# Two passes over x rebuilt: sums of raw x shared among four engines, an offset check on ScalarE, and two depthwise taps on TensorE

## The chip, the cores and the metric

The kernel runs on one core of a Trainium2 chip. The metric is the device time of one execution in microseconds (us). Five instruction streams run beside each other and meet only at semaphores: PE (TensorE; PEld is its weight loads), DVE (VectorE), ACT (ScalarE), POOL (GpSimd) and SP (SyncE, which issues most DMAs).

## The reference, cut to what matters

x has the shape (4, 128, 128, 128): images, channels, rows h, columns w. Two residual blocks follow each other, each behind a group norm over groups of four channels.

```
x = x + L0(gn(x))      # L0: row means of gn(x) -> two Mamba layers -> one weight per (image, channel, row): xm_h
                       #     column means of xm_h * gn(x) -> two Mamba layers -> one weight per column: xm_w
                       #     result xm_w * gn(x)
x = x + L1(gn(x))      # L1: deformable 3x3 convolution: v = gn(x) @ vp_w.T + vp_b
                       #     depthwise 3x3 of gn(x) -> linear -> offsets and masks (216 numbers per pixel)
                       #     bilinear samples of v at the offsets, weighted by the masks, then a linear layer
```

The kernel computes the bilinear samples for offsets between -1 and 1 as a 5x5 window of weights per pixel; a flag tells whether any offset reached one, and a slow general path then runs behind the main loop.

## The kernel before, in words

**Stages.** x is read in 32 bands of 16 rows (NT = 32, eight bands per image, 1 MB each, 128 channels on the partitions). The program runs through: pass 1 (all bands: group statistics and the row sums that make the first sequence), two Mamba layers (`layers(0)`, code of some 245 us), pass 2 (all bands again: column means of xm_h * gn(x), and for each column the sum and the sum of squares of gn(x)), two more layers (`layers(1)`), a stage of tables (alpha and beta, which fold both norms and xm_w into one scale and shift per column), and the main loop over the 32 bands.

**Pass 1.** DVE takes 16 `bn_stats` per band (L962), then aggregates them per image (L971) and adds the half-row means to row sums (L973). x sits in four slots of the buffer A; a slot is loaded again when DVE is through with it (L337). After a short chain of 128x4 operations with ScalarE's square root in it, DVE prepares small constant tables (L997 to L1016), and a flag copy (L1021) releases the layers.

**Pass 2.** Per band ScalarE normalises all of x (L688, into `xn_p2`) and squares the result (L692). TensorE sums the squares over the rows: four matmuls of 128x512 with the identity, which accumulate in PSUM (L840). The product with xm_h is split by rows, GpSimd the first 13 of 16 and DVE the last three (both L486). DVE then sums normalised x (L1123) and the product (L1117) over the rows of the band, each as a strided reduce of 128x2048 to 128x128. At the end of an image DVE adds up the eight parts (L1132 to L1140). `xn_p2`, `xm_p2` and `sq_p2` have two buffers each. A flag copy (L1147) releases `layers(1)`.

**Tables.** As soon as `layers(1)` is done GpSimd fills all of A with zeros in one memset (L524), while DVE begins the tables (L1154). A flag (`tab_ready`, L1186) releases the main loop.

**Main loop.** Each engine runs its own list `ORDER` of steps (step, index, bands ahead), written out by hand; semaphores connect them. For a band: SP loads z (x transposed for the convolution, one buffer) and xn (x for the values, one buffer). ScalarE normalises z (`turned`, L739); TensorE does the first NTAP of nine depthwise taps by matmul (`taps`, L869; each f32 matmul stands in the trace as two records) and DVE adds the others one by one in PSUM (`depthwise`, L1227 and L1230), four quarters per band. Per chunk of two rows, eight a band: TensorE makes offsets and masks (`offsets`, L858, L861), ScalarE the three hat functions max(0, -o), 1 - abs(o), max(0, o) (`hats`, L704 to L708), DVE the smallest middle hat for the flag (L1237), the product with the mask (L1240) and the 3x3 products (`products`, L1251), GpSimd the sums of the 5x5 window (`window`, L530 to L551), TensorE transposes them (L880), ScalarE evicts (L718), DMAs place them in A. Values: DVE scales xn (L1205), GpSimd shifts it (L558), TensorE multiplies (`values`, L888), DVE adds the bias (L1259), and SP writes them out and reads them back as V. At last TensorE applies the weights (`apply`, L901), ScalarE evicts (L759), TensorE projects (`project`, L912), and DVE adds the residual (`final`, L1266), which ScalarE made (`residual`, L750). `proj_ps` (one PSUM buffer) makes each `project` wait for the `final` before it, and `bank[0]` each `values` for the `bias` before it.

The lines that a sentence can't say:

```python
for k in range(NTAP):                                          # taps
    mm = nc.tensor.matmul(acc_ps..., dwd[:, k, :], z[:, QR * q:QR * (q + 1), k:k + W], start=(k == 0), stop=(k == NTAP - 1))
for j in range(4):                                             # pass 2, per band
    mm = nc.tensor.matmul(strip_ps[0][:, 0, :], ident, sq_p2[:, k % 2, j * 512:(j + 1) * 512], start=(k == 0 and j == 0), ...)
```

## Time and profile before

| | |
|---|---|
| median of 3 runs (2894.8 to 2907.01) | 2901.54 us |
| the profiled execution | 2901.83 us |
| its span, first to last instruction | 2899.9 us |
| mean granted TensorE clock | 0.903 of full |

The span leaves 1.9 us of the execution's own time outside. Times in the rows count from the start of the span. A stretch of the program is read by its borders: DVE's flag copies at 132.64 (layers released), ScalarE's last activation of the layers at 376.97 and 908.72, and so on; per band figures of the main loop are sums over 28 bands, from the first `final` of band 1 to that of band 29, divided by 28.

### The profile page before, as it was taken

How to read it: one execution, taken by the hardware profiler on the slowest of the kernel's cores; microseconds unless marked ns; L12 is line 12 of the kernel's file. 1: busy time of each engine (PE TensorE's matmuls, PEld its weight loads, DVE VectorE, ACT ScalarE, POOL GpSimd, SP SyncE). 2: the span in 40 equal slices, each digit the busy share in tenths (PEclk: the TensorE clock that was granted, in tenths of full speed). 3: DMA queues.
4: the chain of work that ended last, by engine and by line, in shares of the span. 5: the costliest groups of instructions: out<-in, count | busy, mean ns of one | idle time of the engine just before them, and what ended most of it. 6: DMA issues, size and time to landing. Idle time of an engine off the chain costs nothing.

```text
span 2899.9 us, 68301 instructions
## 1 busy us (share of the span) xinstructions
PE 2176.8 (75%) x21747; PEld 1321.3 (46%) x21747; DVE 2366.3 (82%) x3417; ACT 1488.8 (51%) x2938; POOL 1632.3 (56%) x2725
## 2 busy tenths in 40 slices
PE   0065664554654688899888998899989999899887
PEld 0011121121211355566566665666566666566565
DVE  9886979998787788788887887888887888788782
ACT  0174744445573345555455554555465655555452
POOL 0073933333766465666666566666666665666663
PEclk9977877776776799999999999999999999999999
DMA  9301043310000167765767567665776567665766
GB/s 354 132 1 42 0 183 116 116 58 0 26 0 0 35 157 184 192 176 157 187 177 200 155 167 183 195 181 161 178 189 196 164 173 186 190 174 158 190 183 176
DMA packets 310279, 412.67 MB, mean 142 GB/s; under 512 B 29508, under 2 KB 244040, under 8 KB 297928
## 3 DMA queue, kind: packets, MB, share of 16 engines
q1 hardware_dynamic: 236488, 378.33, 43.6%
q10 hardware_dynamic: 73728, 33.59, 6.8%
q8 instruction: 29, 0.48, 0.1%
q14 instruction: 34, 0.28, 0.0%
HBM read 267.88 MB, written 76.81 MB: 119 GB/s over the span
## 4 chain that ended last, share of the span: by engine, by line
PE 27%; DMA 14%; DVE 13%; SPq 7%; issue 6%; ACT 2%; POOL 2%; DVEq 0%; POOLq 0%; ACTq 0%
PE strip L869 9%; DMA out<-ob 6%; PE strip L901 6%; PE strip L912 5%; DMA z<-in_xz 5%; DVE strip L1227 5%; SPq L388 4%; DVE T L1251 3%; DMA V<-values 3%; PE bank L888 2%; PE bank L880 2%; SPq L407 2%; ACT z L739 1%; PE omb L861 1%; DVE vrow L1259 1%
## 5 line engine op out<-in xcount | busy, mean ns | idle before, releaser
L1227 DVE SCALAR_TENSOR_TENSOR strip<-z,dw,strip 128x512 f32<-128x512 f32 x640 | 482.8, 754 | 139.3 <-PE strip L869 124.1
L901 PE MATMUL strip<-A,V 120*32 120x64 f32 x16384 | 533.9, 299 | 62.8 <-DMA V<-values 47.8
L901 PEld LDWEIGHTS strip<-A,V 120*32 120x32 f32 x16384 | 471.6, 129 | 109.8 <-ACT O L759 44.1
L1251 DVE TENSOR_TENSOR T<-hat 128x648 f32<-128x648 f32 x512 | 493.3, 1004 | 15.3 <-POOL Wb L551 11.6
L530 POOL TENSOR_TENSOR T<-T 128x144 f32<-128x144 f32 x256 | 145.6, 569 | 549.2 <-DVE T L1251 549.2
L869 PE MATMUL strip<-z,dwd 128*128 128x512 f32 x768 | 373.4, 624 | 30.8 <-ACT z L739 17.8
L704 ACT ACTIVATE hat<-omb 128x288 f32<-128x288 f32 x256 | 103.1, 403 | 503.4 <-issue 175.9
L500 POOL TENSOR_TENSOR WT<-V,A 128x512 f32<-128x512 f32 x128 | 163.4, 1278 | 298.7 <-DVE V L1075 298.7
L739 ACT ACTIVATE z<-z,zab 128x128 f32<-128x128 f32 x576 | 234.9, 488 | 144.8 <-DMA z<-in_xz 136.3
L912 PE MATMUL strip<-O,op 128*128 128x512 f32 x512 | 263.0, 639 | 51.0 <-DVE ob L1266 50.3
L861 PE MATMUL omb<-om_t,dwb 128*128 128x216 f32 x1024 | 259.8, 377 | 0.0
L534 POOL TENSOR_TENSOR T<-T 128x288 f32<-128x288 f32 x256 | 243.6, 952 | 20.1
L718 ACT ACTIVATE WT<-bank 128x512 f32<-128x512 f32 x256 | 153.9, 601 | 194.9 <-PE bank L880 194.8
L828 PE MATMUL bank<-O,cst 128*128 128x512 f32 x256 | 183.6, 817 | 81.4 <-POOL O L507 81.3
L840 PE MATMUL strip<-V,cst 128*128 128x512 f32 x256 | 144.1, 723 | 125.7 <-DVE flag L1140 63.1
L558 POOL TENSOR_TENSOR xn<-xn,beta 128x512 f32<-128x512 f32 x128 | 178.4, 1394 | 100.0 <-DVE xn L1205 100.0
L869 PEld LDWEIGHTS strip<-z,dwd 128*128 128x128 f32 x768 | 141.0, 197 | 194.1 <-issue 151.7
L750 ACT ACTIVATE res<-xn,norms 128x256 f32<-128x256 f32 x256 | 203.1, 879 | 47.2 <-DVE ob L1266 47.2
L486 POOL TENSOR_TENSOR A<-A,res 128x1664 f32<-128x1664 f32 x32 | 104.1, 3257 | 181.7 <-DVE WT L1117 164.2
L880 PE MATMUL bank<-cst,Wb 128*128 128x128 f32 x1024 | 183.6, 304 | 18.2 <-POOL Wb L551 16.7
L861 PEld LDWEIGHTS omb<-om_t,dwb 128*128 128x128 f32 x1024 | 171.9, 191 | 51.7 <-issue 51.5
L888 PE MATMUL bank<-vp_t,xn 128*128 128x128 f32 x1024 | 145.8, 287 | 52.1 <-DVE vrow L1259 51.9
(174 smaller groups left out, 4112.4 us busy)
## 6 DMA issues: line engine op xcount, KB each, us to landing
V<-values SPq DMA_DIRECT2D x256, 480.0 KB
A<-in_xb SPq DMA_DIRECT2D x64, 1024.0 KB, 6.8
z<-in_xz SPq DMA_DIRECT2D x32, 1152.0 KB, 8.3
xn<-in_xp SPq DMA_DIRECT2D x32, 1024.0 KB, 9.2
values<-vrow SPq DMA_DIRECT2D x128, 256.0 KB
A<-WT ACTq DMA_DIRECT2D x512, 64.0 KB, 5.8
A<-WT SPq DMA_DIRECT2D x512, 64.0 KB, 5.7
out<-ob SPq DMA_DIRECT2D x128, 256.0 KB, 6.4
```

Of the source, the lines that this page charges most:

```text
L534: own.did(nc.gpsimd.tensor_tensor(Tc[:, :, 2:7:4, :], Tc[:, :, 3:8:4, :], Tc[:, :, 1:6:4, :], ALU.add))
L739: ins = nc.scalar.activation(row, row, ACT.Identity, scale=zab[:, 0, r:r + 1], bias=zab[:, 1, r:r + 1])
L750: ins = nc.scalar.activation(dst, src, ACT.Identity, scale=std2[:, bass.ds(b, 1)], bias=cb2[:, bass.ds(b, 1)])
L828: nc.tensor.matmul(y_ps[e][:, :], ident, ylev[:, i % RY, :], start=(n == 2), stop=(n == NS + 1)).then_inc(m_acc, 1)
L861: mm = nc.tensor.matmul(dst, dwb[:, (CR * c + r) % (2 * QR), :], om_t[:, :], start=False, stop=(r == CR - 1))
L869: mm = nc.tensor.matmul(acc_ps.rearrange("p (r w) -> p r w", w=W), dwd[:, k, :], z[:, QR * q:QR * (q + 1), k:k + W], start=(k == 0), stop= ...
L880: mm = nc.tensor.transpose(bank[1][0:GG * WR, at:at + W], Wb_g[:, c % NWB, r, :, h], turn)
L888: mm = nc.tensor.matmul(bank[0][:, r * C:(r + 1) * C], xn[:, QR * k + r, :], vp_t[:, :], start=True, stop=True)
L901: mm = nc.tensor.matmul(av_ps[32 * j:32 * j + 32, s % SG, n * 64:(n + 1) * 64], V[0:IN, v0 + 32 * j:v0 + 32 * j + 32], A_p[0:IN, :, :, j, ...
L912: mm = nc.tensor.matmul(proj_ps, op2[:, q, :], got[:, q], start=(q == 0), stop=(q == 1))
L1227: own.did_as(nc.vector.scalar_tensor_tensor(out=acc, in0=src, scalar=dw[:, k:k + 1], in1=acc, op0=ALU.mult, op1=ALU.add), "depthwise")
L1251: ins = nc.vector.tensor_tensor(dst, y, x, ALU.mult)
```

## The change

**Pass 1** (loops are written out now, one band after the other). DVE sums each row of raw x (one reduce of 128x2048 to 128x16). ScalarE squares x less a shift (the mean of the image's first row) into `ring2`, which has two buffers; TensorE sums the squares over the rows as pass 2 does (four matmuls with the identity per band). GpSimd adds up the columns of raw x for six of the eight bands of an image (two adds of 128x1024 per band); DVE takes the bands KPART = (2, 5), the second of them in pass 2, with a strided reduce. A slot is loaded again when DVE, ScalarE and GpSimd are through with it. DVE's constant tables (`prepare`) are made in the middle of the pass, behind band 6. SP issues the loads of the constants ahead of that of the layers' weights.

**Pass 2.** ScalarE (four rows, one activation each) and DVE (twelve rows, one instruction) write (x - mean) * xm_h into `ring2`, and TensorE sums it over the rows. Column sums of gn(x) and of its squares are converted from the raw ones (`normed_columns`). GpSimd has no band work left; at the end of `layers(0)` it folds its column sums (four adds).

**Tables.** GpSimd's memset of A waits for `tab_ready` and is cut into eight pieces.

**Main loop.** The flag's check moves from DVE's reduce to an activation of ScalarE in `hats`, which accumulates max(0, abs(o) - 1). NTAP goes from 3 to 2, so DVE adds seven taps. All five lists ORDER are new.

```diff
-RPOOL = 13
+RACT = 4
+KPART = (2, 5)
-NTAP = 3
+NTAP = 2
...
+            for n in range(NT):            # GpSimd, pass 1
+                if n % BI in KPART:
+                    continue
+                cols, done = half_cols[:, n // BI, :], pool_bands(n)
+                pool.wait_ge(slot1_in[n % NSLOT], 16 * (n // NSLOT + 1))
+                nc.gpsimd.tensor_tensor(cols, cols, x_slot[:, n % NSLOT, 0:PX // 2], ALU.add).then_inc(col_tree, 1)
+                pool.wait_ge(col_tree, done + 1)
+                nc.gpsimd.tensor_tensor(cols, cols, x_slot[:, n % NSLOT, PX // 2:PX], ALU.add).then_inc(p1_col, 1)
...
-            nc.gpsimd.memset(A[:, :], 0.0).then_inc(a_zeroed, 1)
+            pool.wait_ge(tab_ready, 1)
+            pieces = [OP * AROW * i // 8 for i in range(9)]
+            for lo, hi in zip(pieces, pieces[1:]):
+                zeroed = nc.gpsimd.memset(A[:, lo:hi], 0.0)
...
+            for n in range(NT):            # ScalarE, pass 1
+                wait(act, p1_mm, n - 1)
+                if k == 0:
+                    act.wait_ge(p1_shift, b + 1)
+                nc.scalar.activation(ring2[:, n % 2, :], x_slot[:, n % NSLOT, :], ACT.Square, bias=shift1[:, b:b + 1]).then_inc(p1_sq, 1)
...
+            def column_sums(n, got, summed, red):      # TensorE, both passes
+                for ready in got:
+                    pe.wait_ge(ready, n + 1)
+                for j in range(4):
+                    mm = nc.tensor.matmul(strip_ps[0][:, b % 2, :], ident, ring2[:, n % 2, j * 512:(j + 1) * 512],
+                                          start=(k == 0 and j == 0), stop=(k == BI - 1 and j == 3))
+                mm.then_inc(summed, 1)
...
+                for r in range(RACT):      # ScalarE, pass 2
+                    ins = nc.scalar.activation(ring2[:, n % 2, r * W:(r + 1) * W], x_slot[:, n % NSLOT, r * W:(r + 1) * W], ACT.Identity,
+                                               scale=seqs[0][:, h:h + 1], bias=negrw[:, h:h + 1])
...
                 nc.scalar.activation(dst[2], src, ACT.Relu)
-                act.wait_ge(act_own, n)
+                act.wait_ge(act_own, 2 * n - 1)
+                nc.scalar.activation(spare[:, :, :], dst[1], ACT.Relu, bias=minus_one, accum_out=over[:, bass.ds(NCH * t + c, 1)]).then_inc(act_own, 1)
+                act.wait_ge(act_own, 2 * n)
...
-                low = lows[:, bass.ds(NCH * t + c, 1), :].rearrange("p a r -> p (a r)")
-                own.did(nc.vector.tensor_reduce(low, h[:, :, 1].rearrange("p r a n -> p r (a n)"), axis=AX.X, op=ALU.min))
-                own.wait()
```

**DVE, pass 1.** Before, a band was 16 `BN_STATS` and the constant tables stood behind the statistics. Now, from band 3 to band 7 (A holds x, `res` the row sums):

```order
L1039 TENSOR_REDUCE res<-A 128x16 [waits slot1_in3]
L1039 TENSOR_REDUCE res<-A 128x16 [waits slot1_in0]
L1039 TENSOR_REDUCE res<-A 128x16 [waits slot1_in1]
L1039 TENSOR_REDUCE res<-A 128x16 [waits slot1_in2]
L1012 MEMSET ones_three 3x128 [waits bias_mm]
L1013 CAST three<-pm 96x32
L1015 TENSOR_SCALAR op<-op_t,pm 128x128 x2
L1017 TENSOR_SCALAR dwd<-cst,dw 128x128 x2
L1018 TENSOR_TENSOR ob<-ob,omb 3x216
```

Nine more small operations on `om_three` and a copy follow before the row sums of band 7; in pass 1 GpSimd adds columns at that time.

**DVE, pass 2, one band before** (WT takes the sums, A holds xn_p2 and xm_p2):

```order
L486 ISA [waits p2_sum,p2_xn]
L486 TENSOR_TENSOR A<-A,res 128x384
L1123 TENSOR_REDUCE WT<-A 128x128
L119 REGISTER_ALU
L1117 TENSOR_REDUCE WT<-A 128x128 [waits p2_prod,p2_own]
```

and the bands 4 to 9 now (V is `ring2`), with the part of KPART in band 5 and the end of an image behind band 9:

```order
L1217 SCALAR_TENSOR_TENSOR V<-A,norms,res 128x1536 [waits p2_mm,slot2_in0]
L1188 TENSOR_SCALAR res<-res,norms 128x128
L1214 TENSOR_REDUCE xn<-A 128x128 [waits slot2_in1,col_ready]
L1217 SCALAR_TENSOR_TENSOR V<-A,norms,res 128x1536 [waits p2_mm]
L1217 SCALAR_TENSOR_TENSOR V<-A,norms,res 128x1536 [waits p2_mm,slot2_in2]
L1217 SCALAR_TENSOR_TENSOR V<-A,norms,res 128x1536 [waits p2_mm,slot2_in3]
L1217 SCALAR_TENSOR_TENSOR V<-A,norms,res 128x1536 [waits p2_mm,slot2_in0]
L1217 SCALAR_TENSOR_TENSOR V<-A,norms,res 128x1536 [waits p2_mm,slot2_in1]
L1194 TENSOR_REDUCE res<-strip 128x128 [waits p2_mm]
L1196 TENSOR_SCALAR res<-res,norms 128x128 [waits p2_red]
L1201 SCALAR_TENSOR_TENSOR dwb<-dwb,norms,xn 128x128
```

Both big reduces of every band are gone; one of them is left per image, and one instruction of 128x1536 per band has come.

**TensorE, main loop, a stretch in the middle of a band, before** (L912 `project` 2 and 3, L888 `values`, L869 `taps` 3, L858 and L861 `offsets`):

```order
L912 MATMUL strip<-O,op 128x512 [waits out_ready,o_ready]
L912 MATMUL strip<-O,op 128x512
L888 MATMUL bank<-vp_t,xn 128x128 [waits vsb_ready,xn_ready]
L888 MATMUL bank<-vp_t,xn 128x128 x3
L869 MATMUL strip<-z,dwd 128x512 [waits dw_ready,z_ready]
L869 MATMUL strip<-z,dwd 128x512 x2
L858 MATMUL omb<-om_three,ones_three 128x2x216 [waits my_ready,dw_ready]
L861 MATMUL omb<-om_t,dwb 128x216 x2
L912 MATMUL strip<-O,op 128x512 [waits out_ready,o_ready]
L912 MATMUL strip<-O,op 128x512
```

and now (L955 `project`, L901 and L904 `offsets`, L912 `taps` 3):

```order
L955 MATMUL strip<-O,op 128x512 [waits out_ready]
L955 MATMUL strip<-O,op 128x512
L951 REGISTER_ALU
L102 REGISTER_ALU [waits o_ready]
L955 MATMUL strip<-O,op 128x512 [waits out_ready]
L955 MATMUL strip<-O,op 128x512
L102 REGISTER_ALU [waits dw_ready]
L901 MATMUL omb<-om_three,ones_three 128x2x216 [waits my_ready]
L904 MATMUL omb<-om_t,dwb 128x216 x2
L909 REGISTER_ALU
L912 MATMUL strip<-z,dwd 128x512 [waits dw_ready,z_ready]
L912 MATMUL strip<-z,dwd 128x512
```

The taps are one matmul shorter, and two projections stand back to back, the second behind DVE's `final` of the first.

## Rows read from the trace of the kernel before

**Rows 1.** Stretch, length, busy PE PEld DVE ACT POOL (instructions), clock, DMA share, GB/s

```profile
0.00:132.80 132.80, 2.78 (x8) 1.58 (x8) 127.03 (x556) 2.86 (x3) 0.20 (x4) 1.00 0.72 265
377.60:666.60 289.00, 144.08 (x256) 57.36 (x256) 274.49 (x119) 129.87 (x73) 104.11 (x32) 0.76 0.32 118
909.30:937.40 28.10, 2.56 (x10) 2.07 (x10) 25.45 (x35) 1.60 (x3) 14.18 (x1) 0.54 0.00 0
1118.40:2780.90 1662.50, 1502.09 (x18375) 1020.59 (x18375) 1358.52 (x1934) 913.80 (x2072) 1047.09 (x2129) 0.97 0.66 178
```

**Rows 2.** Timeline of pass 1 and of the release of the layers: start, length

```profile
17.94 0.79 PE L785 MATMUL omb<-T,eps 1*128 1x128 f32 x2 [17.94 <-DMA vrow<-in_keep]
122.26 0.17 DVE L975 COPY norms<-mv 128x4 f32<-128x4 f32 x1
127.97 0.17 DVE L997 MEMSET ones_three<- 3x128 bf16 x1
132.64 0.15 DVE L1021 COPY flag<-eps 128x1 f32<-128x1 f32 x1
```

**Rows 3.** Pass 2, groups: count, then busy us, mean ns, idle before

```profile
L840 PE MATMUL strip<-V,cst 128*128 128x512 f32 x256 | 144.1, 723 | 125.7 <-DVE flag L1140 63.1 <-ACT V L692 62.6
L1117 DVE TENSOR_REDUCE WT<-A 128x128 f32<-128x2048 f32 x32 | 116.5, 3653 | 0.0
L486 POOL TENSOR_TENSOR A<-A,res 128x1664 f32<-128x1664 f32 x32 | 104.1, 3257 | 181.7 <-DVE WT L1117 164.2 <-ACT A L688 17.5
L692 ACT ACTIVATE V<-A 128x2048 f32<-128x2048 f32 x32 | 61.2, 1913 | 2.1 <-PE strip L840 1.1
```

**Rows 4.** TensorE's matmuls in pass 2, timeline

```profile
386.76 17.00 PE L840 MATMUL strip<-V,cst 128*128 128x512 f32 x32 [9.82 <-ACT V L692]
408.08 6.28 PE L840 MATMUL strip<-V,cst 128*128 128x512 f32 x8 [4.32 <-ACT V L692]
415.97 3.70 PE L840 MATMUL strip<-V,cst 128*128 128x512 f32 x8 [1.61 <-ACT V L692]
```

**Rows 5.** A short stretch of pass 2, columns as in rows 1

```profile
387.00:392.00 5.00, 5.00 (x6) 1.94 (x7) 5.00 (x2) 4.97 (x3) 4.28 (x2) 0.50 1.01 423
```

**Rows 6.** Pass 2's first activation, timeline

```profile
382.67 2.09 ACT L688 ACTIVATE A<-A,norm 128x2048 f32<-128x2048 f32 x1 [4.59 <-DMA A<-in_xb]
```

**Rows 7.** Prices by line: ns min/median/max

```profile
L500 POOL TENSOR_TENSOR WT<-V,A x128: 1257/1276/1307, 164.1 to 895.1; 128x512 f32<-128x512 f32 x128
L1158 DVE TENSOR_REDUCE norms<-beta x1: 686/686/686, 924.8 to 924.8; 128x4 f32<-128x512 f32 x1
L1135 DVE TENSOR_SCALAR res<-res x4: 219/2424/2431, 454.3 to 665.2; - x4
```

**Rows 8.** The tables' stage, timeline

```profile
909.35 14.73 DVE L1154 TENSOR_SCALAR alpha<-res,norms 128x128 f32<-128x128 f32 x4 [4.19 <-ACT res L674]
909.38 14.18 POOL L524 MEMSET A<- 128x16896 f32 x1 [9.35 <-ACT res L674]
```

**Rows 9.** Main loop, 1118.4 to 2780.9, groups as in rows 3

```profile
L1227 DVE SCALAR_TENSOR_TENSOR strip<-z,dw,strip 128x512 f32<-128x512 f32 x560 | 422.5, 754 | 104.7 <-PE strip L869 91.5
L869 PE MATMUL strip<-z,dwd 128*128 128x512 f32 x672 | 313.5, 602 | 11.1 <-ACT z L739 10.8
L912 PE MATMUL strip<-O,op 128*128 128x512 f32 x448 | 232.2, 644 | 47.3 <-DVE ob L1266 47.3
L739 ACT ACTIVATE z<-z,zab 128x128 f32<-128x128 f32 x504 | 205.8, 488 | 123.2 <-DMA z<-in_xz 123.2
L888 PE MATMUL bank<-vp_t,xn 128*128 128x128 f32 x903 | 128.3, 287 | 41.2 <-DVE vrow L1259 41.2
L708 ACT ACTIVATE hat<-hat,eps 128x288 f32<-128x288 f32 x224 | 121.5, 542 | 0.0
L1237 DVE TENSOR_REDUCE lows<-hat 128x288 f32 (+1 forms) x224 | 99.3, 443 | 0.0
```

**Rows 10.** DMA issues: KB each, median us from issue to landing

```profile
z<-in_xz SPq DMA_DIRECT2D x32, 1152.0 KB, 8.3
```

More of the change, by code:

```diff
@@ L179, in deform_block @@
         hat = sb("hat", [128, 2, CR, 3, 2, P9 * G])
[L180 removed]
+        over = sb("over", [128, NT * NCH])
+        spare = sb("spare", [128, CR, 2 * P9 * G])
         T = sb("T", [128, 2, CR, 3, P9, 3 * G])
@@ L311, in deform_block, with pool_bands @@
         WT_o = WT[:, :, :, :, :].rearrange("p o h s n -> p o (h s n)")
+        def pool_bands(n):
+            return sum(i % BI not in KPART for i in range(n))
         def state_done(eng, l, i):
@@ L834, in _ @@
             layers(0)
-            with pe.Fori(0, NB) as b:
-                pe.wait_ge(p2_red, b)
-                for k in range(BI):
-                    pe.wait_ge(p2_sq, BI * b + k + 1)
-                    for j in range(4):
-                        mm = nc.tensor.matmul(strip_ps[0][:, 0, :], ident, sq_p2[:, k % 2, j * 512:(j + 1) * 512],
-                                              start=(k == 0 and j == 0), stop=(k == BI - 1 and j == 3))
-                    mm.then_inc(p2_mm, 1)
+            for n in range(NT):
+                column_sums(n, (p2_xm, p2_act), p2_mm, p2_red)
             layers(1)
@@ new lines, in _ @@
+            for n in range(NT):
+                b, k = divmod(n, BI)
+                rows = x_slot[:, n % NSLOT, :].rearrange("p (r w) -> p r w", w=W)
+                dve.wait_ge(slot1_in[n % NSLOT], 16 * (n // NSLOT + 1))
+                if k == KPART[0]:
+                    nc.vector.tensor_reduce(part[:, b, 0, :], rows.rearrange("p r w -> p w r"), axis=AX.X, op=ALU.add)
+                nc.vector.tensor_reduce(seqs[0][:, n * RB:(n + 1) * RB], rows, axis=AX.X, op=ALU.add).then_inc(p1_rows, 1)
+                if k == 0:
+                    dve.wait_ge(p1_rows, n + 1)
+                    nc.vector.tensor_scalar(shift1[:, b:b + 1], seqs[0][:, n * RB:n * RB + 1], -1.0 / W, None, ALU.mult).then_inc(p1_shift, 1)
+                if k == 1 and b > 0:
+                    squares_summed(b - 1)
+                if n == 6:
+                    prepare()
@@ new lines, in _ @@
+            dve.wait_ge(p1_rows, NT)
+            own.did(nc.vector.tensor_reduce(tmp4[:, 3, :], seqs[0].rearrange("p (b h) -> p b h", b=NB), axis=AX.X, op=ALU.add))
+            own.wait()
+            nc.vector.tensor_scalar(tmp4[:, 0, :], tmp4[:, 3, :], 1.0 / (H * W), None, ALU.mult).then_inc(stat_mm, 1)
+            dve.wait_ge(stat_mm, 1)
+            own.did(nc.vector.tensor_tensor(mv[:, 0, :], tmp4[:, 0, :], shift1[:, :], ALU.add))
+            own.wait()
+            own.did(nc.vector.tensor_tensor(mv[:, 1, :], mv[:, 0, :], mv[:, 0, :], ALU.mult))
@@ new lines, in _ @@
+            dve.wait_ge(p1_sq, NT)
+            dve.wait_ge(p1_col, pool_bands(NT))
+            own.did(nc.vector.memset(xx_pad[:, :, :, 0:KC - 1], 0.0))
+            pads = dt_pad[:, :, :].rearrange("p e (b l) -> p e b l", b=NB)
+            own.did(nc.vector.memset(pads[:, :, :, W:W + 1], 0.0))
+            squares_summed(NB - 1)
+            dve.wait_ge(p1_q, NB)
+            own.did(nc.vector.tensor_reduce(tmp4[:, 2, :], col_sq, axis=AX.X, op=ALU.add))
+            own.wait()
+            own.did(nc.vector.scalar_tensor_tensor(out=mv[:, 2, :], in0=tmp4[:, 2, :], scalar=1.0 / (H * W), in1=mv[:, 1, :], op0=ALU.mult, op1=ALU.subtract))
@@ new lines, in normed_columns @@
+            def normed_columns(b):
+                total, squares = col_sum[:, b, :], col_sq[:, b, :]
+                own.did(nc.vector.scalar_tensor_tensor(out=total, in0=total, scalar=negH[:, b:b + 1], in1=part[:, b, 1, :], op0=ALU.add, op1=ALU.add))
+                own.wait()
+                own.did(nc.vector.scalar_tensor_tensor(out=squares, in0=total, scalar=gap2[:, b:b + 1], in1=squares, op0=ALU.mult, op1=ALU.add))
+                own.wait()
+                own.did(nc.vector.tensor_scalar(squares, squares, gaph[:, b:b + 1], rstdsq[:, b:b + 1], ALU.add, ALU.mult))
+                own.did(nc.vector.tensor_scalar(total, total, rstd1[:, b:b + 1], None, ALU.mult))
@@ new lines, in _ @@
+            row_weights(0)
+            for n in range(NT):
+                b, k = divmod(n, BI)
+                rows, dst = (x.rearrange("p (r w) -> p r w", w=W) for x in (x_slot[:, n % NSLOT, :], ring2[:, n % 2, :]))
+                dve.wait_ge(slot2_in[n % NSLOT], 16 * (n // NSLOT + 1))
+                if k == KPART[1]:
+                    own.did(nc.vector.tensor_reduce(part[:, b, 1, :], rows.rearrange("p r w -> p w r"), axis=AX.X, op=ALU.add))
+                wait(dve, p2_mm, n - 1)
+                rw = seqs[0][:, n * RB + RACT:(n + 1) * RB].unsqueeze(2).broadcast_to([128, RB - RACT, W])
+                nc.vector.scalar_tensor_tensor(out=dst[:, RACT:RB, :], in0=rows[:, RACT:RB, :], scalar=neg1[:, b:b + 1], in1=rw,
+                                               op0=ALU.add, op1=ALU.mult).then_inc(p2_xm, 1)
+                if k == 1 and b > 0:
+                    sequence(b - 1)
+                    normed_columns(b - 1)
+                if k == 4 and b < NB - 1:
+                    row_weights(b + 1)
+                if n == 4:
+                    dve.wait_ge(col_ready, 1)
```

295 lines of the change are left out of this document (145 added, 150 removed).

## The prediction

> **What bounds the kernel now.** I read the busy time by stage first [rows 1]; the reader is to see that every stage has another limit. In pass 1 DVE is busy for 127.0 of 132.8 us, and everything else waits for it. In pass 2 DVE is busy for 274.5 of 289.0 us; its two strided reduces of 3.65 us per band are most of that (L1117 alone is 116.5 us; L1123 is a second of the same shape) [rows 1, 3]. There the other engines are far from their limits: TensorE 144 us, ScalarE 130, GpSimd 104, DMA 0.32. In the tables' stage the first DVE line lasts 14.73 us for four small operations, beside a GpSimd memset of 14.18 us [rows 8]. In the main loop, 28 bands take 1662.5 us, 59.4 per band. TensorE is busy for 1502.1 / 28 = 53.6 of them, DVE for 48.5, GpSimd 37.4, ScalarE 32.6 [rows 1]. So TensorE is the fullest, with 5.7 us of idle time per band, ended mostly by a `final` (47.3 us in 28 bands) and a `bias` (41.2) [rows 9]; I sum against these.
>
> **Pass 1, part by part.** DVE's 16 bn_stats per band become one contiguous reduce. A contiguous reduce of 128x512 takes 0.69 us [rows 7], so 2048 elements take at most 2.74. 32 of these and four strided reduces of 3.65 [rows 3] make 102 us. GpSimd's add of 1024 columns lies between 1.28 us (512) and 3.26 (1664, partly spent waiting) [rows 3, 7]; in proportion 2.16. 24 bands of two make 104 us. ScalarE's square is 1.91 us, 61 us in all [rows 3]. TensorE's sum is the work of pass 2's L840: eight records per band. Four bands back to back, begun after an idle stretch, took 17.0 us; the same eight records took 6.28 us after one wait and 3.70 after another [rows 4]. Six records filled 5.0 us at a granted clock of 0.50 [rows 5], 0.83 to 0.85 each, so 0.43 at full clock, and 3.4 us per band. 32 bands are 17.0 + 28 x 3.4 = 112 us. Of the four engines TensorE is thus the longest, and it starts latest: its first matmul waits for the constants until 17.94 [rows 2]. Their loads now stand ahead of that of the weights; I take 17, and 1.6 for the two small matmuls ahead. So TensorE ends at 18.6 + 112 = 131. ScalarE's two buffers keep it fed, as a square (1.9) is shorter than a sum (3.4); DMA needs 1 MB per 3.4 us, and 423 GB/s were seen [rows 5].
>
> Behind the last matmul come two reduces (0.69 each), the old chain of small operations (122.26 to 127.97, 5.7 us [rows 2]), four more of 0.17, and the flag: 7.9 us, so the layers start at 138.5. The constant tables, 127.97 to 132.64 before, move under the stream. That is not free. About twelve of them are tensor_scalars, casts or two-input operations, while GpSimd adds. The tensor_scalar L1135 took 0.22 us at the least and 2.42 in the median, as GpSimd's product of the next image falls beside it [rows 7]. At worst they cost 12 x 2.2 = 26 us. Queued behind them on DVE are the row sums of bands 7 and 8 and the shift of the second image, for which ScalarE's square of band 8 waits, and so TensorE. TensorE comes to that at 18.6 + 17 + 4 x 3.4 = 49, DVE to the tables at about 33, which leaves some 4 us of cover. GpSimd has at most four loaded bands, 17 us of adds, before it waits for DVE itself, so 0 to 13 us are lost; I take 5. The layers then start at 143.5 against 132.8: **+10.7** (bounds +5 to +20). Pass 1 gets slower: TensorE's late start takes the place of the aggregation.
>
> **End of layers(0).** GpSimd's four folding adds fall beside DVE's last products. 0 to 4 us; I take **+1.5**.
>
> **Pass 2.** Removed are 64 strided reduces less four, the normalising and GpSimd's products. Per band DVE now has one scalar_tensor_tensor of 128x1536: three times 0.754 us (L1227 [rows 9]) at most, so 1.9 to 2.3. ScalarE has four activations of 0.49 (L739 [rows 9]). Both lie under TensorE's 3.4, which again sets the pace. First operand 5.1 us after the layers' end (377.6 to 382.67 [rows 1, 6]), first product 2, TensorE 112, four stalls of 0.5 where a strided reduce (3.65 + 1.9) exceeds a ring of two bands, and 1.2 for the last reduce and flags: 122.3 against 289.0, **-166.7**. Bounds: TensorE at half clock throughout, 32 x 6.8 = 218 instead of 112, -61; at full clock from the first matmul, -170.
>
> **Tables.** Without the memset beside them the four tensor_scalars take 4 x 0.22 us instead of 14.73: -13.8 [rows 7, 8]. The memset now lies under the stretch behind `tab_ready`, where DVE has five copies and tensor_scalars before TensorE gets its first z. Each can wait for a piece of 14.18 / 8 = 1.8 us: 0 to 9, I take 7, nearest to the row in which the waiting was total. **-7**. GpSimd itself has nothing to do until the first products.
>
> By the Trainium skill ("SBUF — State Buffer", Who interferes with whom) DVE copies and tensor_scalars in their two-port modes and GpSimd exclude each other for a whole instruction, and a reduce on DVE never takes part; by that alone the pieces would cost the full 9 and the sum would be 2 us higher. The trace agrees with the first half [rows 7, 8].
>
> **Main loop.** One tap of three leaves TensorE: 313.5 us for 672 records [rows 9] is 11.2 per band, so 3.7 busy (3.4 by the 0.43). It becomes 50.1. DVE gains four adds of 0.754 (3.0) and loses eight reduces of 0.443 (3.5): 48.0. ScalarE gains eight activations, bounded by 0.41 and 0.54 (L708 [rows 9]): 3.3 to 4.3 of its 27 idle us. They lengthen `hats`, for which `masked` waits, by about what DVE's reduce in `masked` saves. A second floor is the one buffer of z: behind a band's last depthwise step DVE gets the next band's first taps only after the load (8.3 us [rows 10]), six rows of z (6 x 0.41, from 205.8 / 504) and two taps of two records (1.9): 12.7 us. In the new list DVE has about 10.5 us of other steps there, so it waits some 2, and its cycle is not below 50 either.
>
> What decides is how much idle time the new lists leave. If TensorE kept its 5.7, the period would be 55.8. The wait of `values` behind `bias` should go, as `bias` 0 now lies a whole `apply` and an `offsets` ahead of `values` 1. But `project` 2 and 3 stand back to back, and the second waits for a `final` between them (0.69 and its latency) as one did before. I take 55.5, 3.9 less per band. Some 30 periods (32 bands, with the ends counted once) make **-117**; bounds 0 and -280 (no idle time at all).
>
> Sum against the profiled execution: 2901.8 + 10.7 + 1.5 - 166.7 - 7 - 117 = **2623 us**. That execution is within 0.3 us of the median of the runs, 2901.5.
>
> **The rivals.**
> Floor: the lists fit so well that the loop comes to 53 or less, TensorE's 50.1 and some latencies. For it: both floors are at 50. Against it: now they are equal, and before the change 5.7 us were lost with only one of them near. About 2520 us.
> No gain in the loop: DVE's longer chain of seven dependent adds per quarter, or ScalarE's longer `hats`, keeps the period at 58 to 60. For it: DVE already waits 91.5 us for the taps [rows 9]. The gain of the passes stays: about 2740 us.
> Half clock: TensorE's sums run at 1.2 GHz. For it: of pass 2's matmuls many did, and the slow stretch followed a wait of 4.3 us, the fast one a wait of 1.6 [rows 4]. Against it: with 3.4 us of work per 3.4 us there are no such waits, and in the main loop the clock was 0.97 with TensorE 90% busy [rows 1]. One pass costs 106 us more: 2729; both 2835. By the Trainium skill ("TensorE: Matmul & The Clock Gate", Part 1) the throttled state is the default and only activity lifts it, so a pass with gaps would stay slow.
> Slower than before: the load of z. In SP's list it now stands behind the load of xn, which waits for `residual`, which waits for the last `final`. If that delays z by more than the 2 us that I found, DVE, and through `taps` TensorE, wait in every band. The kernel is slower from 161 / 30 = 5.4 us per band above today's, a period of 64.8, at 2902 and more. Against it: ScalarE already waits 123 us for z without such an effect [rows 9].
>
> **How the numbers follow.** Forecast (period 53.5 to 57.8, so 2555 to 2692) 0.74; floor 0.09; no gain in the loop 0.11; half clock 0.03; slower 0.03. The time is that of the forecast. The range, 2540 to 2720, takes in the forecast with the bounds of pass 1 and the edges of both neighbours, and leaves out about 0.2. About 0.5%, 15 us, is what a measurement of this kernel can tell. Faster 0.96, same 0.01, slower 0.03.
>
> **What the profile should show.** Right: the layers start near 143, TensorE is busy without gaps at clock 1.00 through both passes, about 3.4 us per band; pass 2 lasts 120 to 126; L1242 (the first tables) under 2 us; TensorE 50 and DVE 48 us busy per band. Wrong: gaps in TensorE's sums, above all between bands 7 and 8; a reduce of 128x2048 on DVE well over 2.7 us; GpSimd's adds over 2.4, which would make GpSimd the bound of pass 1; a period outside 53 to 58, which moves the sum by 30 us for each us.

## The result, and the profile after

The changed kernel takes 2745.95 us (median of 4 runs, 2743.52 to 2752.0) against 2902.59 for the kernel before in the same runs: a ratio of 0.947, 95% interval [0.944, 0.949]. It is faster by 157 us, where 278 were forecast; 2746 lies above the range. The profiled execution has a span of 2744.2 us.

By stage, with the columns of [rows 1]: pass 1, pass 2, the tables, and 29 bands of the main loop, from the first `final` of one band to that of another.

```profile
0.00:149.40 149.40, 116.19 (x264) 51.32 (x264) 122.71 (x94) 68.02 (x36) 113.55 (x52) 0.96 0.64 236
394.10:519.80 125.70, 115.16 (x258) 49.91 (x259) 80.92 (x67) 57.65 (x132) 0.00 (x0) 0.96 0.74 273
759.50:787.50 28.00, 6.34 (x14) 3.25 (x14) 18.99 (x37) 8.19 (x20) 15.71 (x8) 0.54 0.00 0
946.50:2677.60 1731.10, 1457.47 (x18889) 1032.31 (x18885) 1427.15 (x1884) 1086.84 (x2612) 1086.09 (x2204) 0.94 0.74 177
```

The last line is the surprise. 1731.1 / 29 is **59.7 us per band**, no less than before [rows 1]. TensorE is busy for 1457.47 / 29 = 50.3 of them and VectorE for 49.2, close to the 50.1 and 48.0 forecast. The work became less, and the waiting grew by as much: TensorE stands idle for 9.4 us per band instead of 5.7.

Pass 1 on VectorE and TensorE; the last row answers to the flag of [rows 2].

```profile
17.53 29.52 PE L830 MATMUL strip<-V,cst 128*128 128x512 f32 x64
58.11 84.64 PE L830 MATMUL strip<-V,cst 128*128 128x512 f32 x192 [11.06 <-ACT V L628]
...
32.34 0.17 DVE L1012 MEMSET ones_three<- 3x128 bf16 x1
...
35.01 2.57 DVE L1017 TENSOR_SCALAR dwd<-cst,dw 128x128 f32<-128x128 f32 x2
...
51.29 4.46 DVE L1039 TENSOR_REDUCE res<-A 128x16 f32<-128x2048 f32 x2
...
149.21 0.15 DVE L1094 COPY flag<-eps 128x1 f32<-128x1 f32 x1
```

`prepare`, from 32.34 to 51.29, takes 19 us, and TensorE stands for 11.06 behind it. The layers start 16.6 us later than before.

Pass 2, in groups as in [rows 3]:

```profile
L830 PE MATMUL strip<-V,cst 128*128 128x512 f32 x256 | 114.2, 607 | 9.6 <-DVE V L1217 9.6
L1217 DVE SCALAR_TENSOR_TENSOR V<-A,norms,res 128x1536 f32<-128x1536 f32 x32 | 57.8, 1816 | 39.3 <-PE strip L830 34.2 <-DMA A<-in_xb 5.2
```

TensorE is the bound, as forecast: 114 us of sums in a stage of 125.7, and the other two wait for it.

The tables, as in [rows 8]: the first four operations take 0.88 us instead of 14.73, and copies behind the flag that took 0.4 to 0.6 now take 2.1, beside the memset.

```profile
759.50 0.88 DVE L1242 TENSOR_SCALAR alpha<-res,norms 128x128 f32<-128x128 f32 x4 [4.23 <-ACT res L703]
...
768.64 15.71 POOL L544 MEMSET A<- 128x2112 f32 x8 [18.51 <-DVE flag L1274]
...
772.50 2.15 DVE L1282 COPY O<-beta 128x512 f32<-128x512 f32 x1
```

The main loop, groups as in [rows 9]. Read the last column: who waits, and for what.

```profile
L1314 DVE SCALAR_TENSOR_TENSOR strip<-z,dw,strip 128x512 f32<-128x512 f32 x696 | 524.5, 754 | 44.7 <-PE strip L912 27.2
L944 PE MATMUL strip<-A,V 120*32 120x64 f32 x14928 | 480.9, 299 | 142.6 <-DMA V<-values 89.3 <-DMA A<-WT 53.1
L955 PE MATMUL strip<-O,op 128*128 128x512 f32 x464 | 248.0, 660 | 90.7 <-DVE ob L1350 90.7
L773 ACT ACTIVATE z<-z,zab 128x128 f32<-128x128 f32 x516 | 210.4, 483 | 39.7 <-DMA z<-in_xz 39.7
L1324 DVE TENSOR_TENSOR hat<-hat,omb 128x432 f32<-128x432 f32 x232 | 136.3, 597 | 80.3 <-ACT hat L742 80.2
L1350 DVE TENSOR_TENSOR ob<-strip,res 128x512 f32<-128x512 f32 x116 | 79.7, 687 | 91.2 <-DMA out<-ob 81.6 <-PE strip L955 9.3
```

`apply` waits for the load of V and `final` for a store, and behind `final` waits `project`. The chain of waits shows how these join into a ring. One band, the long pieces:

```profile
1800.53 7.25 DMA out<-ob
1807.80 0.70 DVE ob L1350
...
1808.55 2.66 PE strip L955 x4
...
1811.32 0.70 DVE ob L1350
...
1812.07 3.78 PE strip L955 x4
...
1827.29 0.76 DVE dwb L1317
...
1829.35 8.95 DMA V<-values
...
1838.43 2.10 PE strip L944 x59
...
1848.98 1.72 PE strip L955 x4
...
1859.29 6.53 DMA out<-ob
```

The waits come with a lower clock, too. TensorE had stood for 2.9 us ahead of the first of these projections; its granted clock was 1.00 before that (1803 to 1808), 0.72 in the first projection and 0.54 from 1811.3 to 1817, mostly the lower of its two levels (1.2 GHz). So the same four records took 2.66 and 3.78 us, against 1.72 at 1848.98.

SyncE's own rows say why the two transfers are late:

```profile
1826.04 0.40 SPq L383 DMA_DIRECT2D xn<-in_xp  x1
1828.27 0.61 SPq L377 DMA_DIRECT2D z<-in_xz  x1
1829.35 3.35 SPq L417 DMA_DIRECT2D V<-values  x1
1833.05 0.38 SPq L434 DMA_DIRECT2D out<-ob  x1
...
1859.29 1.09 SPq L434 DMA_DIRECT2D out<-ob  x2
```

The two stores at 1859.29 are those of the band's `final` 3 and the next band's `final` 0. That `final` 3 had ended at 1817.75; its store waited 41.5 us in SyncE's list, behind `load_values` 7, a `write_values` that waits for a `bias`, and last `load_values` 1, which waits for an `apply` (in the chain to 1857.88). The next band's `final` 1 needs the same buffer of `ob` and waits for the landing. And `load_values` 4 is issued behind `load_turned`, which waits for the last depthwise addition (1827.29): V then follows 1 MB of xn and 1.15 MB of z.

### The profile page after: what moved, and what is told of

The parts are those of the page before. It is cut to its first block, busy times and chain, and to the rows that moved or that the text cites. A ratio compares the mean times of both kernels' runs of the same rounds, so it can differ in the third digit from the quotient of the medians.

```text
span 2744.2 us, 67646 instructions
## 1 busy us (share of the span) xinstructions
PE 2131.3 (78%) x21747; PEld 1327.1 (48%) x21747; DVE 2183.3 (80%) x2775; ACT 1635.8 (60%) x3541; POOL 1651.7 (60%) x2752
## 4 chain that ended last, share of the span: by engine, by line
issue 18%; POOL 18%; DVE 14%; DMA 11%; PE 8%; SPq 4%; POOLq 1%; DVEq 1%; ACT 1%; ACTq 0%
DVE strip L1314 7%; DMA V<-values 6%; DMA out<-ob 4%; POOL T L556 4%; SPq L428 3%; DVE T L1335 3%; POOL T L552 3%; POOL T L554 2%; PE strip L912 2%; PE strip L944 2%; POOL Wb L573 2%; POOL xn L580 1%; POOL Wb L570 1%; POOL Wb L571 1%; DVE xn L1293 1%
## 5 line engine op out<-in xcount | busy, mean ns | idle before, releaser
L1314 DVE SCALAR_TENSOR_TENSOR strip<-z,dw,strip 128x512 f32<-128x512 f32 x768 | 578.8, 754 | 61.7 <-PE strip L912 42.2
L1335 DVE TENSOR_TENSOR T<-hat 128x648 f32<-128x648 f32 x512 | 508.0, 1032 | 28.7 <-POOL Wb L573 27.5
L955 PE MATMUL strip<-O,op 128*128 128x512 f32 x512 | 271.5, 656 | 95.3 <-DVE ob L1350 95.2
L912 PE MATMUL strip<-z,dwd 128*128 128x512 f32 x512 | 256.8, 625 | 32.6 <-DVE dwb L1317 19.6
L904 PE MATMUL omb<-om_t,dwb 128*128 128x216 f32 x1024 | 272.1, 391 | 0.0
L830 PE MATMUL strip<-V,cst 128*128 128x512 f32 x512 | 228.4, 608 | 20.6 <-ACT V L628 11.1
L1324 DVE TENSOR_TENSOR hat<-hat,omb 128x432 f32<-128x432 f32 x256 | 150.4, 597 | 88.5 <-ACT hat L742 88.4
L793 ACT ACTIVATE O<-strip 128x512 f32<-128x512 f32 x256 | 152.6, 596 | 101.0 <-PE strip L944 101.0
L904 PEld LDWEIGHTS omb<-om_t,dwb 128*128 128x128 f32 x1024 | 181.8, 202 | 56.4 <-issue 55.5
L923 PEld LDWEIGHTS bank<-cst,Wb 128*128 128x128 f32 x1024 | 154.5, 204 | 105.5 <-issue 74.0
L1350 DVE TENSOR_TENSOR ob<-strip,res 128x512 f32<-128x512 f32 x128 | 88.0, 687 | 135.8 <-DMA out<-ob 117.8
L955 PEld LDWEIGHTS strip<-O,op 128*128 128x128 f32 x512 | 91.4, 199 | 207.9 <-DVE ob L1350 121.3
```

Of the source, the lines that this page charges most:

```text
L830: mm = nc.tensor.matmul(strip_ps[0][:, b % 2, :], ident, ring2[:, n % 2, j * 512:(j + 1) * 512], start=(k == 0 and j == 0), stop=(k == BI ...
L904: mm = nc.tensor.matmul(dst, dwb[:, (CR * c + r) % (2 * QR), :], om_t[:, :], start=False, stop=(r == CR - 1))
L912: mm = nc.tensor.matmul(acc_ps.rearrange("p (r w) -> p r w", w=W), dwd[:, k, :], z[:, QR * q:QR * (q + 1), k:k + W], start=(k == 0), stop= ...
L923: mm = nc.tensor.transpose(bank[1][0:GG * WR, at:at + W], Wb_g[:, c % NWB, r, :, h], turn)
L955: mm = nc.tensor.matmul(proj_ps, op2[:, q, :], got[:, q], start=(q == 0), stop=(q == 1))
L1314: own.did_as(nc.vector.scalar_tensor_tensor(out=acc, in0=src, scalar=dw[:, k:k + 1], in1=acc, op0=ALU.mult, op1=ALU.add), "depthwise")
```

## The experiments

Three theories of the missing gain. **The queue**: the order of SyncE's list makes transfers late, and they close a ring. **ScalarE**: the longer `hats` hold `masked` up. **VectorE's chain**: seven dependent additions per quarter instead of six. Later a fourth came, **placement**. All kernels below ran 4 to 10 times, and their ratio is to the kernel before in the same runs. That kernel's own median was 2899 to 2908 us from one group of runs to the next, so a difference of some 10 us between two groups is not clear.

### Which part of the change

The changed passes with the loop of before (its lists, taps and check; one part of SyncE's steps stays as changed, see below):

```diff
-NTAP = 2
+NTAP = 3
-    ORDER = [...]
+    ORDER = [...]
-    nc.scalar.activation(spare[:, :, :], dst[1], ACT.Relu, bias=minus_one, accum_out=over[...])
+    nc.vector.tensor_reduce(low, h[...], axis=AX.X, op=ALU.min)
```

> The changed passes with the main loop of before: its five lists, three taps, the offset check on VectorE. If the main loop takes what it took before (period 59.4) and only the passes gained, the kernel takes 2901.8 + 16.5 - 163.3 - 8 = 2740 to 2755 us, the time of the changed kernel, and the loop's part of the change is worth nothing. If the loop's part made a gain that something in the new passes or at their border took back, this kernel is well above 2760. If the loop's part cost time, it is below 2735.

Measured 2782.26 us, ratio 0.960 [0.957, 0.963]. The loop's part does gain 36 us against this kernel. But the very loop that took 59.1 us per band before takes 60.4 here:

```profile
961.40:2714.20 1752.80, 1563.73 (x18949) 1061.53 (x18947) 1405.00 (x1998) 942.74 (x2140) 1079.28 (x2196) 0.97 0.68 174
```

That is 1752.8 / 29 = 60.44; the kernel before took 1714.2 us for its 29. So this loop lost some 39 us that no theory had foreseen.

It is not in every instruction the loop of before. In the changed kernel, and here too, SyncE's steps `load_turned`, `load`, `store` and `load_values` each hold one semaphore increment more than before: 1 + 1 + 4 + 8 = 14 per band, which neither the description of the change nor the prediction counts. They show between a load of V and the stores behind it, first in the kernel before, then here:

```profile
1854.42 0.85 SPq L407 DMA_DIRECT2D V<-values  x1
1855.54 0.99 SPq L423 DMA_DIRECT2D out<-ob  x2
```

```profile
1831.13 0.85 SPq L416 DMA_DIRECT2D V<-values  x1
1832.33 1.10 SPq L433 DMA_DIRECT2D out<-ob  x2
```

The gap between the two rows grew from 0.27 to 0.35 us. At 0.06 to 0.08 us each, an estimate from such gaps (0.29 to 0.35 ahead of z), the 14 take 0.8 to 1.1 us of SyncE's list per band, most of the 1.3 us that the loop lost. No run takes them out, so whether they set the period is not shown.

Then the five lists of before alone; two taps and the check on ScalarE stay:

```diff
-POOL_AHEAD, SP_AHEAD = 0, 4
+POOL_AHEAD, SP_AHEAD = 1, 3
-    ORDER = [...]
+    ORDER = [...]
```

> The changed kernel with the five lists of before; two taps and the check on ScalarE stay. Theory of the queue (the order in which SyncE issues loads and stores sets the period, as chains of a load or a store and the work behind it close a ring): the lists decide, so the period moves away from 59.7; TensorE has 3.4 us less work in a ring that was 59.4, so 56 to 58.5 and 2640 to 2710 us. Theory of ScalarE (the longer hats hold masked up): the lists change little, 59 to 60.5 and 2735 to 2770. Theory of VectorE's chain (seven dependent additions per quarter): the same, 2735 to 2770.

Measured 2777.89 us, 0.959 [0.955, 0.962], 60.3 us per band. The new lists are not what loses time: they save 32 us. The theory of the queue had put this run at 2640 to 2710 and missed.

```diff
-    nc.scalar.activation(spare[:, :, :], dst[1], ACT.Relu, bias=minus_one, accum_out=over[...])
```

> The changed kernel without the offset check: the fifth activation of hats is left out (the flag then always reads zero). Theory of ScalarE: masked no longer waits (80.3 us in 29 bands, 2.8 per band), ScalarE loses 6.2 us of work per band, the period falls by 2 to 3 us, 2655 to 2690 us. Theory of the queue: masked's wait is not on the ring, within 10 us of the changed kernel.

Measured 2739.62 us, 0.945 [0.940, 0.949], 59.7 us per band. The theory of ScalarE falls.

```diff
     ORDER = [..., (load_values, 1, 2),
-             (store, 3, 0), (store, 0, 1), ..., (load_turned, 0, 4), (load_values, 4, 2), (store, 2, 1), ...]
+             (store, 0, 1), ..., (load_turned, 0, 4), (load_values, 4, 2), (store, 2, 1), (store, 3, 1), ...]
```

> The changed kernel with one row of SyncE's list moved: the store of final 3 stands right behind that of final 2, instead of behind the next band's load_values 7 and 1. In the trace it is issued 42 us after its final, and the next band's final 1 waits for its landing. Theory of the queue: the wait of final for the out transfer (81.6 us in 29 bands, 2.8 per band) shrinks to under a third, and the period falls by 1 to 3 us, 2655 to 2715 us; what is left of the ring is the load of V behind load_turned. Theories of ScalarE and of VectorE's chain: within 10 us of the changed kernel.

Measured 2698.17 us, 0.930 [0.926, 0.934]: 48 us for the place of one row. The wait of `final` for the store fell from 81.6 to 23.5 us and the period to 1681.7 / 29 = 58.0; V is now the larger wait.

```profile
L960 PE MATMUL strip<-A,V 120*32 120x64 f32 x14917 | 481.4, 299 | 147.2 <-DMA V<-values 105.7 <-DMA A<-WT 41.5
L1366 DVE TENSOR_TENSOR ob<-strip,res 128x512 f32<-128x512 f32 x117 | 80.0, 684 | 23.5 <-DMA out<-ob 23.5
```

```diff
-NTAP = 2
+NTAP = 3
-    for k in ((2, 3, 4), (5, 6, 7, 8))[part]:
+    for k in ((3, 4), (5, 6, 7, 8))[part]:
```

> The changed kernel with three taps on TensorE again and four additions less on VectorE per band; all else, the lists too, as changed. If TensorE's work set the period, it would rise by 3.4 us, 2840 to 2855 us. If VectorE's work did, it would fall by 3 us, 2650 to 2665. Theory of the queue: neither does; on the ring between z and the last depthwise step one tap (0.86) takes the place of one addition (0.77), within 20 us of the changed kernel.

Measured 2723.38 us, 0.937 [0.933, 0.942], 58.8 us per band, with TensorE busy for 52.4 and VectorE for 46.3. The period followed neither engine's work by its full amount; it fell by 0.9 us, when VectorE lost 2.9 and TensorE gained 2.2. In the changed kernel, taking the third tap from TensorE costs 23 us by itself. None of the three guesses held; that of the queue missed by 3 us.

### Placement

```diff
+    pad = sb("pad", [128, 8])
     A = sb("A", [128, OP * AROW])
```

> The changed kernel with one unused tile of 32 bytes per partition ahead of A. The change's longer small tiles moved A, V, WT, Wb, vrow, xn and z by 160 bytes, from multiples of 64 to odd multiples of 32; the pad puts them on multiples of 64 again. With the changed passes and the loop of before, the same loop took 60.4 us per band instead of 59.1, with DMA engines busy for longer per byte. Theory of placement: the transfers get faster, the wait for V falls, the period falls by about 1.3 us, 2700 to 2715 us. Rival: the placement does nothing and the 1.3 us have another cause; within 10 us of the changed kernel.

> The changed passes with the main loop of before (2782 us) and the same 32-byte pad. Theory of placement: the loop takes 59.1 us per band again, 2740 to 2750 us. Rival: no change, 2775 to 2790.

Measured 2718.85 us, 0.933 [0.930, 0.937], for the changed kernel, and 2770.9, 0.951 [0.947, 0.955], for the changed passes with the old loop. An unused tile of 32 bytes is worth 27 us (59.7 to 58.65 us per band) in the one, just short of its forecast, and 11 in the other (60.4 to 60.1), where 39 were expected. So where the tiles begin can change the time, but the other 28 us of the loop of before are not shown to be placement: the loads of A land earlier with the pad, those of xn do not. Without the pad, then with it:

```profile
A<-WT SPq DMA_DIRECT2D x464, 64.0 KB, 5.9
xn<-in_xp SPq DMA_DIRECT2D x29, 1024.0 KB, 9.8
```

```profile
A<-WT SPq DMA_DIRECT2D x464, 64.0 KB, 5.2
xn<-in_xp SPq DMA_DIRECT2D x29, 1024.0 KB, 9.9
```

Before the change the tiles A, V, WT, xn and z began at multiples of 256 bytes (A at 25856), after it at odd multiples of 32 (26016), with the pad at multiples of 64 (26048). Multiples of 256 weren't tried with the new passes, nor SyncE's 14 increments taken out. By the Trainium skill ("DMA: Bandwidth & Descriptors", How a descriptor splits into AXI transactions) a piece that does not start at a multiple of 256 B costs additional beats, for the bytes between that multiple and its start. By an estimate from that rule the pad, which moves V and xn from 160 to 192 bytes past such a multiple, would cost them one beat of 32 B more. The runs with it were faster, so the rule does not explain this gain; for the 28 us no run tests it.

### The bunch of V, xn and z

```diff
-    (load, 0, 3), (load_turned, 0, 4), (load_values, 4, 2), (store, 2, 1), (load_values, 5, 2), (load_values, 6, 2)]
+    (load, 0, 3), (load_values, 4, 2), (store, 2, 1), (store, 3, 1), (load_values, 5, 2), (load_values, 6, 2), (load_turned, 0, 4)]
```

> The changed kernel with two rows of SyncE's list moved: the store of final 3 as in the run before, and load_turned (z), which waits for the last depthwise, from ahead of load_values 4 to the list's end. Theory of the queue: load_values 4, 5 and 6 no longer wait for VectorE, the wait of apply for V (105.7 us in 29 bands) falls to under a third, the period by 1.5 to 3.5 us more, 2590 to 2655 us. Rival: V is late because its transfer of 9.6 us shares the engines with those of xn, z and WT, and only gets its place from z: no gain, 2685 to 2710; or z now comes late, and ScalarE's turned, taps and depthwise wait for it: 2700 and more.

Measured 2894.01 us, 0.995 [0.993, 0.998]: 196 us above the run with the store alone. It is the mechanism of the last rival, brought about by a row that was to gain.

```profile
1860.56 2.42 ACT L789 ACTIVATE z<-z,zab 128x128 f32<-128x128 f32 x6 [11.85 <-DMA z<-in_xz]
```

V's wait is gone (10.3 us in 29 bands), but z now lands 14.0 us after its issue, ScalarE waits 325 us for it, and a band takes 64.6. With the pad besides:

> Both rows moved and the pad. If the theories of the queue and of placement both hold and add, 30 to 45 us below the kernel with both rows moved; if the transfers are off the ring by then, the pad does nothing here.

2899.43 us, 0.995 [0.993, 0.997]: no gain; the ring through z, at 64.6 us per band in both, would explain it. With the store and the pad alone:

> The changed kernel with the store of final 3 moved up and the pad of 32 bytes. If the two are apart (one is a place in SyncE's list, the other the cost of a transfer per byte), they add: 2746 - 48 - 27 = 2671 us, 2660 to 2685, a period of 57. If both only shorten the same wait of final, the pad is worth little beside the store: 2690 to 2700.

2690.54 us, 0.925 [0.921, 0.929]. The two don't add: 8 us below the store alone, with overlapping intervals and the same 58.0 us per band. This is the second guess: both shorten the same wait of `final`.

On this kernel, V ahead of xn and z:

```diff
-    (load, 0, 3), (load_turned, 0, 4), (load_values, 4, 2), ...
+    (load_values, 4, 2), (load, 0, 3), (load_turned, 0, 4), ...
```

> The same with load_values 4 ahead of the loads of xn and z in SyncE's list, instead of behind them (z's own place in time stays). Theory of the queue: V then lands before TensorE comes to apply 4, the wait for V (105.7 us in 29 bands with the store moved) falls to under a third, the period by 1.5 to 3 us, 2590 to 2630 us. Rival: the three transfers, 2.6 MB, come in one bunch, and what V gains z loses; then the wait only moves to turned and taps and the kernel stays within 15 us of the one without this edit.

2674.58 us, 0.921 [0.917, 0.925], 16 us below the run before, where the rival allowed 15; the intervals overlap. In mechanism it is the rival: TensorE no longer waits for V (130.8 to 7.6 us), and the wait moves to z (82 to 140) and xn (42 to 107).

```profile
L790 ACT ACTIVATE z<-z,zab 128x128 f32<-128x128 f32 x517 | 210.7, 482 | 140.0 <-DMA z<-in_xz 140.0
...
L1310 DVE TENSOR_TENSOR xn<-xn,alpha 128x512 f32<-128x512 f32 x117 | 117.2, 1002 | 106.9 <-DMA xn<-in_xp 106.9
```

```diff
-    if n == 6: prepare()
...
     dve.wait_ge(p1_col, pool_bands(NT))
+    prepare()
```

> The same with prepare, the small operations on constants, moved from behind band 6 of pass 1 to behind GpSimd's last addition. In the changed kernel they took 19 us beside GpSimd's additions, and TensorE stood still for 11.1 us behind them. If the stall moves the end of the pass, the layers start at 149.2 - 11.1 + 4.7 = 143, and the kernel is 3 to 7 us faster; if the stream is paced by DMA and GpSimd at its end, they start at 148 to 154.

2669.92 us, 0.917 [0.913, 0.921]. The whole doesn't tell it from the run before, but the stage does: the layers start at 141.0 instead of 150.4, and TensorE's sums have no gap:

```profile
17.53 112.73 PE L847 MATMUL strip<-V,cst 128*128 128x512 f32 x256
```

On this kernel, in turn: three taps (the diff above); z ahead of xn; rows 8 to 15 of xn left out.

```diff
-    (load_values, 4, 2), (load, 0, 3), (load_turned, 0, 4), ...
+    (load_values, 4, 2), (load_turned, 0, 4), (load, 0, 3), ...
...
-    sp.dma_start(xn[:, :, :], ...).then_inc(x_in, 16)
+    sp.dma_start(xn[:, 0:RB // 2, :], ...).then_inc(x_in, 16)
```

> The kernel of the last run but one (store of final 3 moved, pad, load_values 4 ahead, prepare late: 2670 us) with three taps on TensorE again and four additions less on VectorE. With the changed list the third tap on TensorE was 22 us faster than without. If VectorE's chain behind z is what is left on the ring (z's load 11.5 us, taps, then seven additions per quarter), the same gain comes here: 2640 to 2655. If TensorE becomes the bound (52 to 54 us busy of 57), 2670 to 2690.

> The same kernel (two taps) with the load of z ahead of that of xn in SyncE's list. In it z lands 11.8 us after its issue, behind 1 MB of xn and 0.5 MB of V in the same bunch, and ScalarE waits 5.4 us per band for it. Theory of the bunch: z lands some 2 to 3 us earlier, xn as much later; if z is the one on the ring, 2600 to 2645 us; if xn is (VectorE waits 4.3 us per band for it), 2690 and more; if both, no change within 12 us.

> The same kernel with the load of xn cut to half its rows: the other eight rows of each band are left as they stand, so a part of the input is left out. Theory of the bunch: 0.5 MB less lands ahead of z, so z and xn both land 1 to 2 us earlier per band, 2610 to 2645 us. Rival: the period is set by SyncE's time to issue, 30 us in each band and the same number of instructions here, or by an engine: within 10 us of 2670.

Three taps: 2730.54 us, 0.941 [0.939, 0.944], against both of its guesses; here taking the third tap from TensorE is worth 61 us. z first: 2752.73, 0.948 [0.945, 0.950]; VectorE then waits 214.7 us for xn. Half of xn: 2611.37, 0.899 [0.896, 0.902], 55.5 us per band with as many loads:

```profile
936.10:2546.40 1610.30, 1444.68 (x18828) 1016.01 (x18832) 1401.34 (x1885) 1081.73 (x2614) 1062.73 (x2204) 0.98 0.73 181
```

So, in this kernel, the bytes in the bunch hold the period up, and the order that delays xn or z makes it longer. Then the same without leaving anything out:

```diff
-    sp.dma_start(xn[:, :, :], ...).then_inc(x_in, 16)
+    sp.dma_start(xn[:, i * RB // 2:(i + 1) * RB // 2, :], ...).then_inc((x_in, x_rest)[i], 16)
...
-    dve.wait_ge(x_in, 16 * (t + 1))
+    dve.wait_ge((x_in, x_rest)[k // 2], 16 * (t + 1))
...
-             (store, 2, 1), (store, 3, 1), (load_values, 5, 2), (load_values, 6, 2)]
+             (store, 2, 1), (store, 3, 1), (load_values, 5, 2), (load_values, 6, 2), (load_rest, 0, 3)]
```

> The 2670 us kernel (store of final 3 moved, pad, load_values 4 ahead, prepare late) with the load of xn in two halves, nothing left out: rows 0 to 7 where the load stood, rows 8 to 15, which VectorE's scale 2 and 3 need only in the next pass of the list, at the end of SyncE's list. Theory of the bunch: z and the first half land as in the run with half of xn, 2605 to 2630 us. Rival: the second half now delays what follows it (the values' own loads and the store behind them) by as much: 2655 to 2680.

**2607.61 us, 0.897 [0.895, 0.899]**: the fastest kernel of this study, 138 us below the changed one.

```profile
940.00:2550.60 1610.60, 1448.21 (x18828) 1016.12 (x18831) 1399.11 (x1885) 1080.81 (x2614) 1075.35 (x2204) 0.98 0.77 190
```

A band takes 1610.6 / 29 = 55.5 us.

And with z ahead of the first half of xn:

> The same with the load of z ahead of the first half of xn. ScalarE still waited 3.9 us per band for z with half of xn, VectorE 2.7 for xn. If z's wait is the longer arm of the ring, 2580 to 2605 us; if xn's is, 2630 to 2680, as z ahead of the whole of xn was 83 us slower.

2712.38 us, 0.932 [0.930, 0.934]: xn must stay ahead of z, as when it was whole; the loss is above the 2630 to 2680 forecast for that case.

Last, the split and nothing else in the changed kernel:

> The changed kernel with nothing but the split of the load of xn: rows 8 to 15 at the end of SyncE's list. In the changed kernel V lands 8.9 us after its issue, behind xn and z, and apply 4 waits 3.1 us per band for it; half a megabyte less ahead of it is 1.5 to 2 us. Theory of the bunch by itself: the period falls by 1.5 to 2 us, 2685 to 2705 us. Theory of the two rings: as long as final 1 waits for the late store, the ring through the store holds the period and the split alone gives little, 2725 to 2750; the edits are then worth more together than one by one.

2725.01 us, 0.939 [0.937, 0.942]: alone in the changed kernel the split brings 21 us, where it brought 62 behind the other edits; the time lies at the edge of what the theory of the two rings had. The missing gain had several causes in a row, each hiding the next.

## Why the prediction was wrong

By its own sum, on the spans:

| step | forecast | measured |
|---|---|---|
| pass 1, layers start | +10.7 | 149.21 - 132.64 = +16.6 |
| end of layers(0) | +1.5 | 0 |
| pass 2 | -166.7 | 125.7 - 289.0 = -163.3 |
| layers(1) | none | -3.0 |
| tables, to the first depthwise addition | -7 | 27.7 - 36.4 = -8.7 |
| main loop | -117 | +2.8 |

**Pass 1**: TensorE as the longest engine, its start (17.5) and its sums hold: without the stall 32 bands take 112.7 us, where 112 was forecast. The gap stands between bands 7 and 8, where the prediction looked for it. Mis-sized was the stall behind `prepare`: 11.1 us where 5 was taken, inside the bounds of 0 to 13. Seven of its fifteen operations waited for one of GpSimd's additions (2.36 us): one in each pair of tensor_scalars (2.57 for the pair of a row above), and three casts and two subtractions of 2.2 to 2.6 each, which take 0.26 and 0.37 behind the last addition. By the Trainium skill ("SBUF — State Buffer", Who interferes with whom) copies, casts and tensor_scalars can block for a whole instruction of GpSimd, and operations with two inputs in SBUF do so too when GpSimd reads; the trace agrees, with the 2.58 us of a subtraction of 3x216.

**Pass 2** and **tables**: right in mechanism and within 4 us.

**Main loop, the step that failed**: "What decides is how much idle time the new lists leave", and 55.5 taken, from TensorE's busy time plus the idle time of before. The busy times came out as forecast; the idle time grew from 5.7 to 9.4 us per band, and 120 of the 123 us missed lie here. The wait that it had wrong is that of `project`: it counted "a `final` between them (0.69 and its latency) as one did before", but `project` waited 90.7 us in 29 bands, as the `final` ahead of `project` 2 itself waited for a store. Three things stand in the place of the 55.5. First, the store of `final` 3 in SyncE's list, which the order of instructions shows and the prediction did not follow: 48 us. Second, the placement of the tiles, which the diff shows only as small tiles that grow: 27 us here by itself, through the same wait, so nothing per band beside the moved store; in the loop of before 11 of 39 us, the other 28 open. Third, the bunch of V, xn and z. The prediction did price the load of z, but by the 8.3 us of a z that had little beside it; in the kernels where it closes the ring it takes 10 to 14. With the store moved, the pad, V ahead and xn split, a band takes the 55.5 us that were forecast. That is luck and not the forecast's reasoning borne out: 55.5 was an extrapolation, and TensorE still waits for `final` and ScalarE for z there.

Two sizes besides: the check took ScalarE 6.2 us per band (0.55, and 0.22 for the read of the accumulator, eight times) where 3.3 to 4.3 were forecast, and a period of 53.5 gives 2563 by the prediction's own sum, not 2555.

**The rivals**: "no gain in the loop", at 2740, gave the time but not the mechanism. Leaving the check out brought 6 us, inside the noise; one addition less per quarter, with its tap back on TensorE, 23. "Slower", by z behind the load of xn, did not happen in the changed kernel, whose ScalarE waits only 39.7 us for z; the experiment with `load_turned` last shows that it was near: 2894 us at a period of 64.6, where the rival had put the limit at 64.8.

Open stay the 28 us of the loop of before (SyncE's increments, the placement to 256 bytes, or another), the 3.0 us of layers(1), and why three taps are 23 us faster in the changed list and 61 us slower in the mended one.

## What to carry to other kernels

In a loop whose engines are 85% busy, price the rings that run through the transfers, not the engines: follow each store and load in the issuing engine's list from the moment its data is ready to the moment it is issued. A load that several steps share can be split, with the half that is needed later at the list's end. After any change of tile sizes, look at where the big tiles now begin. And when an old loop is put back to tell two parts of a change apart, compare it instruction by instruction: here 14 increments per band stayed behind.
